# Four-layer adapter and feed-forward kernel: gated up projection's first tiles made in the feed-forward's tail, and the last stage's operands made in the stages before it

## The edit

Room and banks of the feed-forward that are used up before its end become shared (`Lead`). In the feed-forward's last block of tokens, after the latent parts and before the last four layer norms, the first eight weight tiles of gated up, its four low-rank tiles and its first two token tiles are loaded and split, and eight copies stack the low-rank rows; TensorE ends the stage with the products of the first two weight pairs and the low-rank inner products. The gate and up weights lie in memory tile by tile. In both mixtures the bias add goes from GpSimd to VectorE. Layer 3's block matrices are made in the output projection (`l2_out`), and its folded base and first three token tiles in the second mixture (`Fold`); `l3` starts with the mixing products.

```diff
+class Lead:
+    def __init__(self, S, mem):
+        def tile(name, shape, dt=F32R):
+            return mem.enter_context(S["nc"].sbuf_tensor("lead_" + name, shape, dt))
+        self.up = [tile("up" + q, [P, 4, 1024]) for q in "HL"]
+        self.fc1 = [tile("fc1" + q, [P, 4, 256]) for q in "HL"]
+        self.mix = tile("mix", [P, 3072])
+        self.y0 = tile("y0", [P, 2 * 4 * D])
+        self.bm, self.ids = tile("bm", [P, 256], F32), tile("ids", [1, NB], I32)
+        self.banks = [mem.enter_context(S["nc"].psum_tensor(f"bank{i}", [P, D], F32)) for i in range(8)]
+        flat = self.up[0][:, :, :].rearrange("p a n -> p (a n)")
+        self.aw = flat.rearrange("p (a n) -> p a n", a=16)
+        rest = self.up[1][:, :, :].rearrange("p a n -> p (a n)")
+        self.base = [[tuple(room[:, 512 * (4 * f + 2 * m + z):512 * (4 * f + 2 * m + z) + 512].rearrange("p (k n) -> p k n", k=4)
+                            for z in range(2)) for m in range(2)] for room in (rest, self.y0) for f in range(2)]
+        self.ast = self.mix[:, 0:2048].rearrange("p (a n) -> p a n", a=16)
+        self.nat = [self.mix[:, 2048 + 512 * i:2560 + 512 * i].bitcast(F32) for i in range(2)]
+        self.first = [[self.banks[6], self.banks[7]], [self.banks[4], self.banks[5]]]
+        self.inner = self.banks[1]
...
+    front = Front(st, S["y0"], ident, 4, lambda t: sl(yT[t // 4 % 2], S_, S_, slice(t % 4 * P, (t % 4 + 1) * P)),
+                  lead.banks[6:8], S["gather_in"])
+    pw = lead.banks[0:6]
+    halves = (slice(0, P), slice(P, 256))
+    w2 = Weights(st, 3, 1024, [(*lead.base[f][m], A[n][f].rearrange("p (k n) -> p k n", k=4))
+                               for f in range(4) for m, n in enumerate(("wgT", "wuT"))] +
+                 [(lead.aw[:, 8 * m:8 * m + 4, h], lead.aw[:, 8 * m + 4:8 * m + 8, h], rows_of(A[n], 0, 4)[:, :, h])
+                  for m, n in enumerate(("agT", "auT")) for h in halves], name="stage2", pooled=False, bufs=w.raw.bufs)
+    tokens = Front(st, S["x1"], ident, 2, lambda t: sl(fc1, S_, S_, slice(t * P, (t + 1) * P)), lead.banks[6:8],
+                   name="tokens", bufs=front.nat.bufs[0:2])
...
+            def lead_in():
+                w.ready_to(sp, 11)
+                for k in range(3):
+                    w2.fetch(sp, k)
+                sp.wait_ge(front.turned, NT)
+                for t in range(2):
+                    sp.wait_ge(*xr.landed(t, 2))
+                    tokens.fetch(sp, t)
+                for k in range(3, 12):
+                    w2.fetch(sp, k)
...
                         front.high(act, t)
+                else:
+                    for k in range(12):
+                        w2.high(act, k)
+                        if k == 3:
+                            for t in range(2):
+                                tokens.high(act, t)
...
                         front.low(dve, t)
+                else:
+                    for k in range(12):
+                        w2.low(dve, k)
+                        if k == 3:
+                            for t in range(2):
+                                tokens.low(dve, t)
+                    w2.ready_to(dve, 11)
+                    dve.wait_ge(ids1_in, 16)
+                    dve.wait_ge(ex_mm, 2)
+                    r = [dve.alloc_register(f"dvelead{m}") for m in range(8)]
+                    dve.reg_load(r, lead.ids[0:1, 0:8])
+                    for j in range(8):
+                        v = dve.snap(r[j], min_val=0, max_val=15)
+                        dve.tensor_copy(lead.ast[:, :, 16 * j:16 * j + 16], lead.aw[:, :, bass.ds(v * 16, 16)]).then_inc(stacked, 1)
...
                         front.turn(pe, t)
+                else:
+                    for t in range(2):
+                        tokens.turn(pe, t)
...
                     mm3(pe, bank(cb, 12 + 3 * t)[:, :], [(sl(lat, S_, k, c), sl(exf, S_, k, S_)) for k in range(2)]).then_inc(fc2_mm, 1)
+            w2.ready_to(pe, 11)
+            pe.wait_ge(tokens.lo, 2)
+            for f in range(2):
+                for m in range(2):
+                    if f == 1:
+                        pe.wait_ge(*((logit, NT - 1), (shared, NT - 1))[m])
+                    mm3(pe, lead.first[f][m][:, 0:256], [(sl(lead.base[f][m], S_, k, S_), sl(fc1, S_, k, S_)) for k in range(4)], stop=False)
+            pe.wait_ge(stacked, 8)
+            pe.wait_ge(logit, NT)
+            for m in range(2):
+                mm3(pe, lead.inner[:, 256 * m:256 * m + 256],
+                    [((lead.ast[:, 8 * m + k, :], lead.ast[:, 8 * m + 4 + k, :]), sl(fc1, S_, k, S_)) for k in range(4)])
...
+    xT = [lead.fc1, st.pair("xT1", [P, 4, C])]
...
+    pw = lead.banks[0:6]
+    def base_tile(m, f):
+        return lead.base[f][m] if f < 4 else sl(wp, S_, m, S_, slice((f - 4) * P, (f - 3) * P))
+    w = Weights(st, 5, D, [(*base_tile(m, f), A[n][f].rearrange("p (k n) -> p k n", k=4))
+                           for f in range(4, FT) for m, n in enumerate(("wgT", "wuT"))],
+                pooled=False)
...
-            sp.wait_ge(*before_x.landed(0))
-            front.fetch(sp, 0)
-            w.fetch(sp, 0)
-            w.fetch(sp, 1)
-            sp.wait_ge(*before_x.landed(1))
-            front.fetch(sp, 1)
-            for k in range(2, 6):
+                    stack_row(sp, r, c, j)
+            stack_rows(0, range(4))
...
-            sp.dma_start(ids[:, :], A["ids1"].rearrange("(a n) -> a n", a=1)).then_inc(ids_in, 16)
-            sp.dma_start(bm[:, :], A["bmask"]).then_inc(bm_in, 16)
-            sp.wait_ge(ids_in, 16)
-            for k in range(6, 12, 2):
-                stack_rows(0, range(k - 6, k - 4))
-                w.fetch(sp, k)
-                w.fetch(sp, k + 1)
...
-            tokens(0)
-            for k in range(10):
-                w.high(act, k)
+            r = [act.alloc_register(f"actad{m}") for m in range(8)]
+            act.reg_load(r, ids[0:1, 0:8])
+            for j in range(4, 8):
+                stack_row(act, r, 0, j)
...
-            tokens(0)
-            for k in range(8):
-                w.low(dve, k)
-            w.ready_to(dve, 7)
-            dve.wait_ge(ids_in, 16)
-            lora_rows(0)
-            w.low(dve, 8)
-            w.low(dve, 9)
-            dve.wait_ge(bm_in, 16)
             lora(0)
...
-            front.turn(pe, 0)
-            front.turn(pe, 1)
-            pe.wait_ge(front.lo, 2)
-            for f in range(3):
-                w.ready_to(pe, base_at(f) + 1)
-                base(0, f)
-            lora(0)
+            base(0, 2)
+            base(0, 3)
             for n, (c, f) in enumerate(steps):
-                if n >= 3:
+                if n >= 4:
                     if c == 0:
...
 class Blocks:
...
-    def on_vector(self, dve):
-        dve.wait_ge(self.wg_in, 16 * NB)
-        dve.wait_ge(self.jm_in, 16)
-        for m in range(4):
-            gs = slice(4 * m, 4 * m + 4)
-            for j in range(4):
-                dve.tensor_scalar(self.wx[:, gs, j, :], self.wg[:, gs, :], self.jm[:, j:j + 1], None, ALU.mult).then_inc(self.masked, 1)
-            yield
-            dve.wait_ge(self.hi, m + 1)
-            low_part(dve, sl(self.bd, S_, gs, S_, S_), self.wx[:, gs, :, :]).then_inc(self.lo, 1)
-            yield
+    def mask(self, dve, m):
+        if m == 0:
+            self.w.ready_to(dve, len(self.w.tiles) - 1)
+            dve.wait_ge(self.wg_in, 16 * NB)
+            dve.wait_ge(self.jm_in, 16)
+        for j in range(4):
+            dve.tensor_scalar(self.wx(m)[:, :, j, :], self.wg[:, 4 * m:4 * m + 4, :], self.jm[:, j:j + 1], None,
+                              ALU.mult).then_inc(self.masked, 1)
+    def high(self, act, m):
+        act.wait_ge(self.masked, 4 * m + 4)
+        act.activation(self.bd[0][:, 4 * m:4 * m + 4, :, :], self.wx(m), ACT.Copy).then_inc(self.hi, 1)
+    def low(self, dve, m):
+        dve.wait_ge(self.hi, m + 1)
+        low_part(dve, sl(self.bd, S_, slice(4 * m, 4 * m + 4), S_, S_), self.wx(m)).then_inc(self.lo, 1)
...
+class Fold:
...
+    def fetch(self, sp):
+        A = self.A
+        sp.dma_start(self.cf[:, :], A["coef"]).then_inc(self.cf_in, 16)
+        sp.dma_start(self.sc[:, :], A["scal"]).then_inc(self.sc_in, 16)
+        sp.dma_start(self.araw[:, :, :], rows_of(A["a3n"], 0, 2)).then_inc(self.a_in, 16)
+        sp.dma_start(self.braw[:, :, :], rows_of(A["bt3"], 0, 2)).then_inc(self.b_in, 16)
+    def late(self, sp, tt, stores):
+        if tt == 1:
+            sp.dma_start(self.whole[:, :, :], rows_of(self.A["base3"], 0, 4)).then_inc(self.whole_in, 16)
+        if 6 <= tt < 9:
+            t = tt - 6
+            sp.wait_ge(*stores.landed(t, 2))
+            sp.dma_start(self.xn[t][:, :], self.src[t * P:(t + 1) * P, :]).then_inc(self.xn.sem(t), 16)
     def on_scalar(self, act, tt):
-        if 2 <= tt < 6:
-            m = tt - 2
-            gs = slice(4 * m, 4 * m + 4)
-            act.wait_ge(self.masked, 4 * m + 4)
```

(175 more changed lines are left out.)

175 lines of the change are left out of this document (76 added, 99 removed).

## The program it belongs to

```python
# layer 0, feed-forward: relu-squared MLP plus gated latent expert, layer norm
x = x + _L0_ffn_ref(...)
# layer 1, conditioner: gate = silu(x Wg + (x Ag[r]) Bg[r]); up = x Wu + (x Au[r]) Bu[r]; down(gate * up), r per sequence
# layer 1 and 2, feed-forward: x W_base + b_base + sum_e gate_e(x) (x A_e) B_e
# layer 3, conditioner and feed-forward
w = weights[subjects]                       # one 32 x 32 matrix for each of 64 sequences
c = jnp.einsum('bct,bcd->bdt', x, w)
out = jnp.einsum('bsd,od->bso', c, W) + bias
xa = jnp.einsum('bsd,erd->ebsr', c, A)
upd = jnp.einsum('ebsr,eor,e->bso', xa, Bf, coeffs * scales)
x = x + out + upd
```

## The kernel as it stood

| | us |
|---|---|
| median of 3 runs (3486.12 to 3491.93) | 3490.33 |
| the profiled execution, and its span | 3486.69, 3484.9 |
| TensorE matmuls busy (share of the span) | 3303.1 (95%) |
| VectorE busy (share of the span) | 2325.4 (67%) |
| GpSimd, 32 bias adds of the two mixtures, mean of one | 1.318 |
| gated up: first turning of tokens starts, after 10.18 us of idle time | 379.02 |
| gated up: first weight product starts, after 2.70 us of idle time | 386.84 |
| last stage: start of the chain; load of `araw` in it | 3396.03; 4.99 |
| TensorE's waits for the mixtures' additions on VectorE, 9 in all | 10.2 |

### Its profile

One profiled execution on the slowest core, in us unless ns is written; L12 is line 12 of the kernel. 1 busy time (PEld: TensorE's weight loads), 2 busy tenths in 40 slices (PEclk: granted clock), 3 DMA queues, 4 the chain that ended last, 5 costly groups with the idle time before them and its releaser, 6 DMA issues. The chain is left out here.

```text
span 3484.9 us, 69495 instructions
## 1 busy us (share of the span) xinstructions
PE 3303.1 (95%) x22214; PEld 3048.6 (87%) x22214; DVE 2325.4 (67%) x6609; ACT 1764.9 (51%) x4303; POOL 1369.3 (39%) x2426
## 2 busy tenths in 40 slices
PE   7799799999989999999799999989999998999988
PEld 5688699988878888888799999989999998888877
DVE  6444444445457777778888888888888886322274
ACT  4322222233227778788566666656666665322212
POOL 0221100000017878888556555555555552100022
PEclk9899899999999999999899999999999999999999
DMA  5410532234545555556766666656666666533333
GB/s 204 131 59 26 135 95 81 74 113 130 187 160 162 181 168 179 183 173 206 230 215 218 210 216 216 208 181 207 214 215 213 211 216 195 177 109 109 109 124 124
DMA packets 456501, 571.95 MB, mean 164 GB/s; under 512 B 171657, under 2 KB 341449, under 8 KB 439242
## 3 DMA queue, kind: packets, MB, share of 16 engines
q1 hardware_dynamic: 436426, 429.08, 39.5%
q0 software_dynamic: 19712, 138.42, 11.3%
HBM read 394.60 MB, written 172.75 MB: 163 GB/s over the span
## 5 line engine op out<-in xcount | busy, mean ns | idle before, releaser
L2316 PE MATMUL l2a_x<-l2a_pt,l2a_V 128*128 128x128 f32 x4096 | 542.5, 275 | 4.4 <-DVE l2a_pn L2257 3.6
L2316 PEld LDWEIGHTS l2a_x<-l2a_pt,l2a_V 128*128 128x128 f32 x4096 | 503.2, 193 | 5.0 <-issue 4.9
L2234 DVE CUSTOM_DVE_ANT_0 l2a_sm<-l2a_s,l2a_B 128x544 f32<-128x544 f32 x512 | 369.6, 722 | 92.6 <-PE l2a_s L195 80.4
L1479 POOL TENSOR_TENSOR moe_xr<-moe_xr,moe_bias 128x512 f32<-128x512 f32 x32 | 42.1, 1318 | 960.7 <-DMA moe_xr<-s_x 960.6
L2184 ACT ACTIVATE l2a_p<-l2a_sm,l2a_st 128x544 f32<-128x544 f32 x512 | 379.8, 742 | 27.9 <-DVE l2a_st L2237 27.6
L2043 POOL CAST l2a_K<-cache 128x256 fp32r x768 | 294.4, 433 | 223.4 <-issue 223.4
L2043 POOL CAST keys<-cache 128x256 fp32r x750 | 298.4, 447 | 188.2 <-issue 112.0
L2170 ACT ACTIVATE l2a_pt<-l2a_t 128x512 f32<-128x512 f32 x512 | 305.6, 597 | 128.3 <-PE l2a_t L2302 128.0
L2302 PE MATMUL l2a_t<-ident,l2a_p 128*128 128x128 f32 x2048 | 336.1, 287 | 5.4 <-ACT l2a_ao L2177 5.4
L2302 PEld LDWEIGHTS l2a_t<-ident,l2a_p 128*128 128x128 f32 x2048 | 288.4, 210 | 6.5 <-issue 5.9
L2248 DVE TENSOR_SCALAR l2a_p<-l2a_p,l2a_st 128x512 f32<-128x512 f32 x512 | 280.8, 548 | 18.2
(11 more groups left out here) (766 smaller groups left out, 8715.1 us busy)
## 6 DMA issues: line engine op xcount, KB each, us to landing
s_qT<-l2q_qo SPq DMA_DIRECT2D x128, 512.0 KB, 2.9
head<-s_qT SPq DMA_DIRECT2D x64, 512.0 KB, 5.8
l2a_Q<-s_qT SPq DMA_DIRECT2D x64, 512.0 KB
s_ao<-l2a_ao SPq DMA_DIRECT2D x64, 512.0 KB, 4.9
l2o_a<-s_ao SPq DMA_DIRECT2D x128, 256.0 KB, 3.0
s_kn<-l2q_ko SPq DMA_DIRECT2D x128, 128.0 KB, 3.1
head<-s_kn SPq DMA_DIRECT2D x32, 512.0 KB, 6.0
l2q_stage<-in_wqkv SPq DMA_DIRECT2D x32, 384.0 KB, 4.1
```

What stands on the lines that cost most here:

```text
L1479: pool.tensor_tensor(xr[tt][:, :], xr[tt][:, :], bias[:, :], ALU.add).then_inc(biased, 1)
L2234: dve.tensor_tensor_reduce(out=smr[sc % 2][:, :], in0=ps_s[sc % 2][:, 224:768], in1=Br[g % 2][:, :], scale=1.0, scalar=-3e38, op0=ALU.add, ...
L2316: pe.matmul(px[:, P:256], V[:, k * D + hg * P:k * D + hg * P + P], pt[:, k, :], start=k == 0, stop=False)
```

## A guess before measuring

TensorE was taken to be busy for nearly the whole span, so only its idle stretches could be won. Terms: 14 + 18 - 7 - 5 = 20 us gained, so 3470 us, range 3456 to 3484.

## Measured

The kernel now needs 1.1% less time.

The changed kernel takes 3452.71 us (median of 4 runs, 3450.07 to 3454.84) where the kernel before took 3490.82 (4 runs): a ratio of 0.9893, 95% interval 0.9876 to 0.991, that is 31 to 43 us less. The forecast was 3470 with a range from 3456 to 3484: the direction was right, the gain nearly twice as large as forecast. The profiled execution took 3453.69, its span 3451.9 against 3484.9.

What follows compares the result with a forecast made beforehand.

Steps and rivals of the forecast that it cites:

- The step that failed: Both mixtures of experts: added VectorE work, partly offset by removed block masks, loses 7 us in the second, 5 in the first.
- the fold's products on TensorE: Last stage: loads and folding go, the fold products alone being 7.28 us.
- The joint before gated up: Start of gated up: about 24 us of TensorE waits go, a later feed-forward close eats part: gain 14 us.
- The forecast close: End of the feed-forward: about 12 us of VectorE work before the last layer norms makes it close some 10 us later.
- The last stage: Start of the last stage: loads and folding go, one mixing with its split remains: gain 18 us.
- The 3 us: Last stage: one mixing with its split, about 3 us, remains before the first output product.
- The forecast's rival: Splitting loads close the feed-forward 25 us later, mixtures take full 11 and 13.7: about 3498 us; slower by over 0.2%: 0.05.

## Review

### Why the prediction was right in direction and wrong in size

The main cause of the outcome: the change took waits off TensorE's path at three places (the start of gated up, the start of the last stage, the additions of the mixtures), and the price on VectorE that was forecast for it did not appear, because the GpSimd adds that it replaced had already been holding VectorE up. TensorE's matmuls were busy 3303.1 us before and 3303.2 after, so the 33.0 us between the two profiled spans are idle time of TensorE. Counted as the length of a stretch less TensorE's busy time in it, the idle time is 14.8 us less up to the end of gated up, 7.2 less in the two mixtures (6.4 to 3.9 and 11.0 to 6.3) and 11.7 less in the last stage (15.0 to 3.2). The medians lie 38.1 us apart (3490.82 and 3452.71); where the 5.1 us more lie, the traces do not show.

Two parts had runs of their own: without the early work on gated up, all else changed, the kernel took 3465.27 us instead of 3452.71, 12.6 more; with the bias adds back on GpSimd it took 3461.1, 8.4 more. Such numbers are no shares of the 38.1: with the adds back, the two mixtures were 8.1 us longer than before the change, since they also make layer 3's operands.

**The step that failed: the two mixtures were charged with 12 us.** The prediction added the bias adds (11 us in each mixture) and layer 3's preparations to VectorE, set VectorE's idle time against them and forecast a loss of 7 us in the second mixture and 5 in the first. Measured, the second is 96.2 us long instead of 96.5, the first 89.6 instead of 91.2: 1.9 us won where 12 were to be lost. The adds did cost 21.9 us on VectorE, but its busy time rose only from 2325.4 to 2327.3. On GpSimd most of the adds had put a hold on VectorE instructions whose operands lie in SBUF (ten of the 16 in the second mixture): in the kernel before one of 0.17 us took 1.27, beside a GpSimd add of 1.28. Adding 32 GpSimd adds whose results nobody reads to the changed kernel made VectorE busy 12.9 us longer with the same instructions, and the kernel 11.7 us slower. The Trainium skill ("SBUF — State Buffer", Who interferes with whom) says that a VectorE instruction with two SBUF inputs, or in a two-port mode, and a GpSimd instruction that reads SBUF shut each other out for the whole instruction. This case agrees: 1.27 beside 1.28 us, while VectorE's additions with one operand in PSUM took 0.684 us before and 0.683 after. The clue lay in the trace of the kernel before: instructions on eight elements with a mean of 0.385 us that take 0.23 in most tiles of the timeline.

**Put at nothing: the fold's products on TensorE.** The forecast took them off the last stage and did not add them where they went. In the second mixture TensorE ran 472 products instead of 448 and was busy 89.9 us instead of 85.5. By itself this would have made the loss larger; the waits that went outweighed it.

**Also missed: where the work stands in the tile.** Many of these holds fell into the chain of gates ahead of the addition that frees TensorE's bank; VectorE's own add stands behind that addition, in time in which TensorE has products. So replacing some 16 us of holds by 21.9 us of work is a gain: with the adds back on GpSimd the first mixture took 93.8 us and the second 102.0, although VectorE was busy 6.0 us less, and TensorE's waits for the additions came to 8.1 us, where they had been 10.2 before the change and were 3.2 after it. Moved alone in the kernel before, the adds still gave 3.3 us (ratio 0.9987, 0.9978 to 0.9997). The prediction treated VectorE's busy time as the price and never asked which instruction TensorE waits for.

**The joint before gated up: forecast 14, measured 12.6 by the times, 18.4 between the two traces.** The forecast counted about 24 us of waits for tokens, split weights and gated products and took off 10 for a longer feed-forward. Of the 18.4, 14.8 are idle time of TensorE; in the other 3.6 the same 4342 products took less time. The forecast close, 10 us later, came out at 12.7 (388.2 against 375.5), as VectorE splits twelve weight tiles and stacks rows ahead of the last four layer norms. Taking the early work back moved gated up's end by 8.9 us in the trace. Why the numbers differ is not settled: in two kernels with this stage unchanged it ended at 754.7 and at 750.3, and the weight layout alone, which was priced at nothing, changed the time by 1.2 us, within its noise.

**The last stage: forecast 18, measured 14.8.** The forecast took off the loads and the fold and left one mixing with its split, about 3 us. The load and the fold went as forecast. What was left out is TensorE's clock. TensorE idles 3.43 us before the stage; then its granted clock was 0.50, the lower level of 1.2 GHz, and rose some 10 us later. The first 24 mixing products took 5.35 us. With 12 products added in that gap, whose results nobody reads, the clock stayed at 1.00, the same products ran at about 0.11 us each, and the stage took 69.7 us instead of 74.0. In three other kernels with the same last stage and no such products it took 72.5 to 72.6 us, so the clock cost 2.8 to 4.3. The 3 us are right for the full clock: there, the first output product starts 2.94 us after the first mixing product (3380.62 and 3377.68).

**The forecast's rival** (VectorE held by the splitting loads until the feed-forward closes 25 us later, and the mixtures paying in full) did not happen: the feed-forward closed 12.7 us later, TensorE's new wait for VectorE in its tail is 5.3 us, and the mixtures did not get longer.

Open: whether the bias move is worth more on top of the change (8.4 us) than on its own (3.3). The times do not settle it. The traces put a difference into the second mixture: where it also makes layer 3's base, it took 102.0 us with the adds on GpSimd and 95.1 to 97.5 with them on VectorE; where it makes the block matrices instead, 94.6 and 96.5 against 94.2. That a hold finds less slack beside the base is argued, not shown.

### What to carry to other kernels

Before work is moved off GpSimd onto a fuller VectorE, look on the timeline for short VectorE instructions that take several times their usual time and end together with a GpSimd one: those holds are already part of the bill, and the move may cost nothing. Then ask which VectorE instruction TensorE waits for, and put the new work behind it: its place counts for more than its busy time. Work that moves to another stage is charged there on every engine that does it, TensorE too. Where a stage starts after a pause of TensorE, price its first products at the clock that the trace grants after such a pause.

### What the runs showed of the hardware that was not expected

- A GpSimd add of 128 x 512 floats in SBUF took 1.28 us and held a VectorE instruction of 0.17 us for 1.27. Sixteen in each mixture cost VectorE some 16 us over both (21.9 us of adds gone, 6.0 us less busy).
- An addition with one operand in PSUM took its usual 0.69 us beside a GpSimd add.
- Times with the adds on GpSimd lie further apart: 3453.88 to 3467.49 in five runs, against 3450.07 to 3454.84 in four with them on VectorE; in the kernel before 14.4 us in 21 runs, against 6.6 in eleven with only the adds moved. That the holds cause this is not shown. The first mixture took 89.5 to 89.8 us in four traces with the add on VectorE, and 91.2, 93.2 and 93.8 in three with it on GpSimd.
- After 3.43 us without a product the granted clock was 0.50; after 0.69 us, with the gap filled, it was 1.00. Between these two the last stage differs by 4.3 us. In the kernel without the early work the first twelve products behind a pause of 3.43 us still ran 0.11 us apart, and only then 0.21: the clock can fall after the pause is over.
